# Another order for the opening of an attention and mixture-of-experts kernel

## The diff under test

The inputs `xT` are the second transfer issued and not the fourth; the rows of the constants that hold the ones and low-part columns are issued from ScalarE's queue. The key weights of groups 0 and 1 are reordered by ScalarE and not by VectorE. The scalings of the query weights of groups 1 to 3 stand between the roundings and placings, and not ahead of them. The start values of the key tiles of group 3 are set by GpSimd in one copy; those of group 2 stay on ScalarE, half of them in the opening, half later. TensorE runs 5 and not 8 products to warm up.

```diff
-ZERO_STEPS = (2, 1, GH, GH)
-WARM_UPS = 8
+ZERO_STEPS = (2, 1, GH, 1)
+WARM_UPS = 5
...
             sp.dma_start(wqk[:, 0], wqk_in[0]).then_inc(wqk_loaded[0], 16)
-            columns = packed_in.rearrange("(j r) c -> j r c", r=ROWS)
+            sp.dma_start(xT[:, 0, :], xT_in[0]).then_inc(xT_loaded[0], 16)
             sp.dma_start(packed[0:DATA, 0:BV], columns[:, 0:PARTS, 0:BV]).then_inc(columns_loaded, 16)
-            sp.dma_start(packed[DATA:P, 0:BV], columns[:, PARTS:ROWS, 0:BV]).then_inc(columns_loaded, 16)
-            sp.dma_start(xT[:, 0, :], xT_in[0]).then_inc(xT_loaded[0], 16)
...
-            G.tensor_copy(k_head[:, GH:2 * GH, :], one_rows[:, :].unsqueeze(2).broadcast_to([P, GH, T])).then_inc(keys_zeroed[1], 1)
+            for g in (1, 3):
+                G.tensor_copy(k_head[:, GH * g:GH * (g + 1), :],
+                              one_rows[:, :].unsqueeze(2).broadcast_to([P, GH, T])).then_inc(keys_zeroed[g], 1)
...
+            def stack_keys(g):
+
+                act.wait_ge(wqk_loaded[g], 16)
+                A(stacked_k[:, g, 0:DATA].rearrange("p (j r) -> p j r", j=GH),
+                  wqk[:, g, 1, :].rearrange("p (j r) -> p j r", r=ROWS)[:, :, 0:PARTS], ACT.Identity).then_inc(keys_stacked, 1)
...
+            act.dma_start(packed[DATA:P, 0:BV], columns[:, PARTS:ROWS, 0:BV]).then_inc(columns_loaded, 16)
             act.wait_ge(one_rows_set, 1)
-            zero_keys(2)
+            zero_keys(0)
+            stack_keys(0)
+            zero_keys(1)
             act.wait_ge(columns_loaded, 32)
             scale_queries(0)
...
             act.wait_ge(bias_set, 2)
-            for g in range(1, NG):
-                scale_queries(g)
+            stack_keys(1)
...
+            high_qk(0)
+            scale_queries(1)
+            high_qk(1)
+            scale_queries(2)
+            place_keys(0)
+            scale_queries(3)
+            place_keys(1)
+            high_qk(2)
+            high_qk(3)
             for w in (1, 0):
                 split_own(0, w)
-            zero_keys(3)
+            for j in (2, 3):
+                zero_keys(j)
...
-            stack_keys(0)
...
-            stack_keys(1)
```

More of the change, by code:

```diff
@@ L459, in moe_attention_kernel @@
         stacks = nc.dram_tensor("stacks", (B, 2, NG * GH, SPLIT, D, T), F32, kind="Internal").ap()
+        columns = packed_in.rearrange("(j r) c -> j r c", r=ROWS)
         block = ctx.enter_context(nc.Block())
@@ L941, in _, with zero_keys @@
             A = nc.scalar.activation
[L944 to L948, removed]
+            def zero_keys(j):
+                A(tiles(k_head[:, 2 * GH + j, :]), ident[:, :].unsqueeze(1).broadcast_to([P, NT, P]),
+                  ACT.Identity, bias=one_rows[:, j:j + 1], scale=0.0).then_inc(keys_zeroed[2], 1)
+            def stack_keys(g):
+                act.wait_ge(wqk_loaded[g], 16)
+                A(stacked_k[:, g, 0:DATA].rearrange("p (j r) -> p j r", j=GH),
+                  wqk[:, g, 1, :].rearrange("p (j r) -> p j r", r=ROWS)[:, :, 0:PARTS], ACT.Identity).then_inc(keys_stacked, 1)
             def scale_queries(g):
@@ L1090, in _, with place_keys @@
                       "copy_y": copy_y, "second_scaled": second_scaled}
[L1091 to L1100, removed]
+            def place_keys(j):
+                act.wait_ge(*stacked(0))
+                act.wait_ge(row_of_set, 1)
+                act.wait_ge(keys_zeroed[0], 1)
+                A(k_head[:, j, :], high[:, KEYS[0], :].bitcast(F32), ACT.Identity,
+                  bias=one_rows[:, j:j + 1], scale=row_of[:, j:j + 1]).then_inc(keys_in[j], 16)
+            high_qk(0)
[7 more added lines that the diff above has]
+            high_qk(3)
             for w in (1, 0):
                 split_own(0, w)
-            zero_keys(3)
+            for j in (2, 3):
+                zero_keys(j)
             for slot in range(SLOT_FIRST, SLOT_END):
@@ L1118, in link @@
                 dve.wait_ge(dve_link, links[0])
[L1120 to L1124, removed]
             V.memset(k_head[:, 0, :].bitcast(F32), 0.0).then_inc(keys_zeroed[0], 1)
```

## The program it belongs to

```python
# x: (16, 512, 128), 16 heads of 8
def attn(x):
    q, k, v = (heads(x @ W.T + b) for W, b in ((Wq, bq), (Wk, bk), (Wv, bv)))
    scores = jnp.einsum('bqhd,bkhd->bhqk', q, k) * attn_scale[0]
    scores = jnp.where(mask, -jnp.inf, scores)      # chunks of 64
    out = jnp.einsum('bhqk,bkhd->bqhd', jax.nn.softmax(scores), v)
    return out.reshape(B, T, C) @ Wo.T + bo
x = layernorm(x + attn(x))
x = layernorm(x + ffn(x))    # 8 experts, hidden 256, the top 2 of each token
```

## Where the time went without the edit

| what | value |
|---|---|
| time, median of 3 runs | 181.06 us (180.86 to 187.04) |
| profiled execution, its own time | 181.07 us |
| span of core 7, the slowest | 179.4 us |
| spans of all cores | 175.1 to 179.4 us |
| busy share of the span, TensorE / VectorE / ScalarE / GpSimd | 88% / 64% / 58% / 31% |
| chain that ended last: PE, issue, DVE, ACT, DMA | 55%, 15%, 10%, 8%, 3% |
| first scaling of query weights on ScalarE (core 7) | starts at 4.57 us |
| bias columns ready on ScalarE (core 7) | 5.74 us |

### Profiler output for the unedited kernel

How to read it: one execution, slowest core, us unless ns; L and a number is a source line. 1 busy time by engine, 2 the same in 40 slices (tenths; PEclk the granted TensorE clock), 3 DMA queues, 4 the chain that set the end, 5 groups by cost and what they waited for, 6 DMA issues and landing times.

```text
span 179.4 us, 2830 instructions; the slowest of 8 cores (175.1 to 179.4 us)
## 1 busy us (share of the span) xinstructions
PE 157.7 (88%) x855; PEld 98.9 (55%) x855; DVE 114.7 (64%) x428; ACT 104.5 (58%) x203; POOL 56.2 (31%) x107
## 2 busy tenths in 40 slices
PE   6859898998989799799797889899999999999950
PEld 5558686555564555665544337457656564666410
DVE  5677988879697876987898133272944709744131
ACT  8687779756695655855657557514575445444111
POOL 7599218324448433531244213100300001100002
PEclk9987999999999969999999789999999999999996
DMA  2550785996317230000000000344000034620001
GB/s 54 136 129 22 214 216 181 309 238 179 101 27 172 124 93 0 0 0 4 0 0 2 4 0 4 125 163 167 18 0 0 3 118 149 177 85 4 0 0 58
DMA packets 8415, 14.69 MB, mean 82 GB/s; under 512 B 1456, under 2 KB 2736, under 8 KB 8144
## 3 DMA queue, kind: packets, MB, share of 16 engines
q1 hardware_dynamic: 8400, 14.51, 27.6%
HBM read 10.51 MB, written 3.70 MB: 79 GB/s over the span
## 4 chain that ended last, share of the span: by engine, by line
PE 55%; issue 15%; DVE 10%; ACT 8%; DMA 3%; POOL 1%; POOLq 1%; ACTq 0%; SPq 0%; DVEq 0%
PE ps L786 12%; PE ps L771 11%; PE ps L742 9%; PE ps L891 6%; PE ps L874 5%; DVE ps L1166 4%; ACT queries L1009 3%; PE ps L716 2%; DVE nmax L1181 2%; DMA sbc<-shares 2%; PE ps L755 2%; ACT probs L1019 1%; ACT hs L1059 1%; PE ps L809 1%; PE ps L847 1%
## 5 line engine op out<-in xcount | busy, mean ns | idle before, releaser
L1166 DVE CUSTOM_DVE_ANT_0 ps<-ps,neg 128x512 f32<-128x512 f32 (+3 forms) x128 | 59.9, 517 | 15.2 <-PE ps L742 14.4
L1019 ACT ACTIVATE probs<-ps 128x512 f32<-128x512 f32 (+1 forms) x96 | 46.9, 532 | 21.4 <-PE ps L771 21.3
L771 PE MATMUL ps<-queries,k_head 128*128 128x512 f32 (+3 forms) x128 | 39.8, 359 | 3.1 <-ACT queries L1009 3.1
L742 PE MATMUL ps<-k_head,queries 128*128 128x512 f32 (+3 forms) x128 | 38.9, 348 | 2.3 <-ACT k_head L1098 2.3
L617 POOL TENSOR_SCALAR_AFFINE_SELECT probs<-probs 128x128 f32<-128x128 f32 x64 | 24.6, 407 | 50.6 <-ACT probs L1019 50.5
L1059 ACT ACTIVATE hs<-ps,packed 128x512 f32<-128x512 f32 x32 | 22.0, 692 | 24.4 <-PE ps L874 24.1
L1275 DVE TENSOR_TENSOR hs<-hs,sbc 128x512 f32<-128x512 f32 x32 | 21.3, 688 | 22.5 <-DMA sbc<-shares 12.6
L771 PEld LDWEIGHTS ps<-queries,k_head 128*128 128x128 f32 x128 | 23.7, 193 | 20.5 <-ACT probs L1019 10.4
L891 PE MATMUL ps<-hs,w 128*128 128x512 f32 x64 | 31.9, 595 | 0.0
L742 PEld LDWEIGHTS ps<-k_head,queries 128*128 128x128 f32 x128 | 23.1, 198 | 4.7 <-DVE queries L1155 2.7
L786 PE MATMUL ps<-probs,v_aug 128*32 128x512 f32 (+3 forms) x256 | 24.4, 462 | 0.7 <-POOL probs L617 0.7
(11 more groups left out here) (130 smaller groups left out, 167.7 us busy)
## 6 DMA issues: line engine op xcount, KB each, us to landing
sbc<-shares SPq DMA_DIRECT2D x16, 256.0 KB, 3.4
stacks<-y1h SPq DMA_DIRECT2D x8, 256.0 KB, 3.5
k_head<-stacks SPq DMA_DIRECT2D x24, 48.0 KB
queries<-stacks SPq DMA_DIRECT2D x6, 192.0 KB, 3.2
stacks<-y1l SPq DMA_DIRECT2D x4, 256.0 KB, 4.0
sbc<-w_in SPq DMA_DIRECT2D x1, 1024.0 KB, 8.8
w<-w_in SPq DMA_DIRECT2D x1, 1024.0 KB, 6.8
wqk<-wqk_in SPq DMA_DIRECT2D x4, 128.0 KB, 3.0
```

The source lines that it names most:

```text
L742: mm = nc.tensor.matmul(max_bank(n)[1][:, at:at + P * (i + 1)], queries[:, NG * b + g, P * i:P * i + P], k_head[:, h, 0:P * (i + 1)], star ...
L771: mm = nc.tensor.matmul(score_bank(n)[:, at:at + T - P * i], k_head[:, GH * g + j, P * i:P * i + P], queries[:, NG * b + g, P * i:T], star ...
L1019: A(probs[:, gg % 2, j, at:at + width], score_bank(n)[:, 0:width], ACT.Exp).then_inc(exp_done, 1)
L1166: ins = V.tensor_tensor_reduce(scores, scores, neg[:, T - P * (i + 1):T], 1.0, MASKED, ALU.add, ALU.max, smax[:, GH * g + j, i:i + 1])
```

## Forecast, written ahead of the run

It took ScalarE to set the pace of the first eleven microseconds, with a chain mostly on TensorE afterwards. Its sum, 1.6 - 0.4 + 0.5, is 1.7 us off 181.06: 179.3 us predicted, between 177.6 and 180.9 us.

## Timing with the edit

The kernel now needs 2.2% more time.

The changed kernel takes 185.08 us (183.44 to 186.27) where the kernel before took 180.96 us beside it: the ratio is 1.0222, with a 95% interval of 1.015 to 1.0294. It is slower, and outside the range that was given; whether by more than 2% the interval leaves open. Ratios here are of undisturbed runs alone, so they differ from the quotient of the medians. The profiled execution took 185.71 us; its slowest core is core 5.

A forecast was written before the change was run, and what follows sets the result against it.

The forecast's parts named there:

- The first rounding starts at about 6.2 us: ScalarE, opening: with only one scaling and one key reordering ahead, the first rounding starts at about 6.2 instead of 8.19 us.
- The first score product starts 1.6 us earlier: Core 7, opening: first placing of keys starts near 8.4 us, first score product near 9.3 instead of 10.87 us.
- What is earlier there reaches the end: After the opening: the chain is mostly TensorE, so what is left of the 1.6 us gain should reach the end.
- GpSimd gives back 0.4 us: GpSimd, opening: second copy and wait for fourth scaling make own weights and second group's subtractions 0.7 us later; 0.4 us counted.
- A shorter idle gap gives back half a microsecond of clock: TensorE, core 7, 10.8 to 16 us: shorter idle raises the 0.67 granted clock; up to a microsecond, half taken.
- The way to no gain: TensorE, opening: five warm-ups leave projections at the lower clock, late second group stalls it; 181.5 us, no own chance given.

## Review

### Why the prediction was wrong

**The main cause.** GpSimd waits for all four of ScalarE's scalings of the query weights before it builds the weights of the unstacked projections (the own weights), and the change moved the fourth scaling behind the first placing of keys. GpSimd's first step for the own weights went from 8.96 to 11.62 us (medians of the cores), its later subtractions with it. Those then lay on VectorE's two maxima steps, two short instructions that finish a group's row maxima. The steps took 0.59 and 1.20 us instead of 0.18 and 0.19, and the maxima were put as rows for the first exponentials at 22.21 us instead of 20.36. With that one wait taken away and the rest of the change kept, the kernel ran at 0.9963 of the time of before (0.9904 to 1.0022) instead of 1.0222; with the scalings alone moved in the kernel before, the median went from 181.15 to 184.79 us. The smaller number of warm-up products acted through the same wait: with eight of them in the changed kernel GpSimd came at 10.57 us and the kernel took 183.18 us.

The sum of the prediction set a gain of 1.6 us at the first score product against 0.4 us lost on GpSimd. Measured were no gain there and 1.85 us lost where the first maxima are put as rows. Step by step:

- *The first rounding starts at about 6.2 us.* Wrong: 7.56 us on the profiled core. ScalarE itself was free only at 6.93, since its first scaling waited for the constants and began at 5.45 instead of 4.57. The rest is the projection, which the sum took as free. The inputs were issued 1.56 us earlier but the projection began only 0.3 us earlier (5.45 against 5.74), as their transfer took 4.1 us instead of 2.9; and the first four projection products took 2.08 us instead of 1.13. The prediction read 1.13 us from core 7; four of the eight cores took about 2.07 already before, and all eight after the change.
- *The first score product starts 1.6 us earlier.* Wrong in this kernel: 11.15 us by the medians, before and after. The warm-up products, 5 instead of 8, account for about 1.1 us of it: the five ended near 4.0 us, 1.4 us ahead of the projection, and with 8 of them the first score product came at 10.09 us. With the scalings alone moved it came at 9.89, so the mechanism existed and was hidden.
- *What is earlier there reaches the end.* Wrong even where the gain appeared. Where the first score product came 1.15 us earlier (without GpSimd's wait, eight warm-ups against five), the first rows of maxima came only 0.32 us earlier, because the maxima steps met GpSimd's subtractions, which end at 19.04 us. In this opening two chains meet at the first rows, and GpSimd's has little slack: about 0.5 us on core 4 before, and none on core 5, where the first maxima step already took 0.41 us.
- *GpSimd gives back 0.4 us.* This step decided the outcome. The right wait was named, with the wrong size and the wrong victim. The delay was 2.7 us, not 0.7, since the fourth scaling followed a placing that was itself 1.8 us later than reckoned (10.21 us against 8.4). And it was not the maxima of the second group that paid first, but the maxima steps of the first: 1.85 us at its rows, 2.4 us by the second group's. Own weights made on time but subtractions made 2.3 us late, by extra work on GpSimd, put the rows of the changed kernel back to within 0.3 us (21.91 us at the first, 100.12 at the last). The median core of that run took 2.7 us more than before, where that of the changed kernel took 3.2 us more; the ratio of its times, 1.0116 (0.9997 to 1.0234), is less certain.
- *A shorter idle gap gives back half a microsecond of clock.* The lower stretch did leave 10.8 to 16 us (a granted clock of 1.00 there after the change), but before only two of the eight cores had it. After the change every core has one later: 0.78 in 22.3 to 30 us on three cores, the slowest among them, and 0.57 to 0.77 from 64 to 68 us on the other five, against one core before. On these five the stretch took about 1.6 us more.
- *The way to no gain* named five warm-ups and a late second group, at 181.5 us. Its first half came true: all eight cores ran the first projections at the lower rate. But that acted through the wait of GpSimd. With eight warm-ups in the changed kernel GpSimd came 1.05 us earlier and the kernel took 183.18 us (ratio 1.0131), with about half of the loss of the median core gone; without GpSimd's wait, five warm-ups brought no loss (0.9963). The late GpSimd was the point, and its price was too low.

What stays open: the loss grows from 3.2 us at the last rows of maxima to 4.1 us at the end, by the medians. On the two slowest cores of the profile the first eight transfers of the expert shares took 4.7 to 5.1 us, where the median on the slowest core before was 3.4, and two of them lie on the chain that ended last. But two cores of the run without GpSimd's wait show a median above 4.8 us too, so the change need not be the cause, and no run isolates it. No run separates either what the late subtractions cost by lying on the maxima steps from what they cost by delivering the second group's keys late. Whether the three warm-ups are worth anything once GpSimd does not wait is also not settled.

### What to carry to other kernels

When an operation is moved later on an engine to let another one pass, list everybody who waits for the moved one: here a second reader on GpSimd waited for the last of four scalings, and a move that freed 1.3 us on ScalarE's chain cost 1.4 us on GpSimd's even in the kernel before. A gain in an opening counts only if all the chains that meet at its end have moved; read the slack of the other chain (here the end of GpSimd's subtractions against the start of the maxima steps) before adding up the first one. Take durations of an opening from several cores, since one core's projections took 1.13 us and another's 2.07 in the same execution.

### What the runs showed of the hardware

Two short VectorE steps of 0.18 and 0.19 us took 0.59 and 1.20 us when GpSimd's subtractions ran beside them, and the profile counts this as busy time, not as a wait. On core 5 of the changed kernel the first step ended at 20.47 us and the first of GpSimd's two subtractions at 20.43, the second step at 21.70 and the second subtraction at 21.65. In every run in which they met, each lengthened step ended 0.04 to 0.05 us behind the end of a subtraction. The Trainium skill's page "SBUF — State Buffer", in "Who interferes with whom", says that VectorE and GpSimd share one pair of ports; a VectorE instruction with two inputs in SBUF, or in a mode that uses both of its ports, contends for it with a GpSimd instruction that reads SBUF, and the one that comes second is blocked until the other's has ended. This trace agrees: both steps ended with GpSimd's instructions. The kernel before already showed the price in its fifth group of maxima, where the second step met another GpSimd instruction (core 4):

```profile
59.69 1.26 POOL L648 TENSOR_TENSOR w1l<-sbc,w1h 128x512 fp32r<-128x512 f32 x1
59.81 1.19 DVE L1181 SCALAR_TENSOR_TENSOR nmax<-smax,nmax 128x16 fp32r<-128x16 f32 x1
```

The first products of a kernel can run at half speed while the windows view says otherwise. In the changed kernel four projection products took 2.08 us on core 5, and 1.13 us on core 7 with eight warm-ups. The products of core 5 in the timeline, and a window over them:

```profile
5.45 2.08 PE L706 MATMUL ps<-xT,stacked_k 128*128 128x256 f32 x4 [1.42 <-DMA xT<-xT_in]
...
7.32 1.91 PE L706 MATMUL ps<-xT,scaled_q 128*128 128x256 f32 x4
...
9.02 1.25 PE L706 MATMUL ps<-xT,stacked_k 128*128 128x256 f32 x4
```

```profile
5.40:9.20 3.80, 3.75 (x9) 3.04 (x10) 0.74 (x1) 2.47 (x8) 3.51 (x2) 1.00 0.50 124
```

The 1.00 behind the busy times stands for the granted clock, but it is not measured: the trace's clock records for this core begin only at 9.46 us, and there single products go from 0.63 to 0.38 us and follow each other every 0.21 instead of every 0.43 us. So until then the clock was at the lower of its two levels. On every core of every run here the products change their pace where the first clock record begins, or are fast from the start where it lies ahead of them. With five warm-ups, which end near 4.0 us, it begins between 9.2 and 11.5 us on all cores of the changed kernel; with eight, which end between 5.0 and 5.3 us, between 4.5 and 7.7. In the kernel before, also with eight, it begins by 6.6 us on four cores and only after 9.5 on the other four; what sets these apart is not shown.

An earlier issue is not an earlier landing: the inputs, 256 KB, landed 2.7 to 3.1 us after their issue as the fourth transfer and 3.7 to 4.3 us after it as the second (eight cores each).
